# Constant products in TensorE's waits, and a last stage that transposes X ahead of the end

### Which function is being tuned?

```python
def _L0_conv_ref(...):      # cluster, then a small MLP on concat(feature, up)
    ...
    up = up @ upfc_w.T + upfc_b
    up_map = jnp.broadcast_to(up[:, :, None, None], (N, C, H, W))
    h = jax.nn.relu(conv2d(jnp.concatenate([feature, up_map], axis=1), t1_w, t1_b, 0))
    return jax.nn.relu(conv2d(h, t2_w, t2_b, 0))
def _L0_ffn_ref(...):       # top-k tokens per image by a router, gelu MLP on those
    weights = (jnp.einsum('bsd,do->bso', x, wr) + br)[..., 0]
    ...
def _L1_conv_ref(...):      # gate s per image and channel
    ori_y = bands.mean(axis=(3, 4))
    a1 = jax.nn.sigmoid(jnp.einsum('bkc,oc->bko', ori_y, w_enc) + b_enc)
    ...
    s = jax.nn.sigmoid(jnp.maximum(y @ w1.T, 0.0) @ w2.T)
    return x * s[:, :, None, None]
def _L3_ffn_ref(...):       # two of 8 experts per image
    logits = jnp.mean(x, axis=1) @ Wr + br
    routing_weights = jax.nn.softmax(logits, axis=-1)
    scale = jnp.where(expected_loads > capacity, capacity / expected_loads, 1.0)
    routing_weights = jax.nn.softmax(routing_weights * scale, axis=-1)
    top_w, top_i = jax.lax.top_k(rw_tok, K)
    ...
    out = jnp.einsum('ne,end->nd', w_dense, y).reshape(B, S, D)
    return _layer_norm(out + x, gamma, beta)
t = t + _L3_ffn_ref(_ln_t(t), ...)
x = _from_tokens(t, x)
```

### What was edited?

It adds constant products (`keep_clock`) at eleven places in the front (layer 0 and the gate of layer 1, and ahead of layer 1's experts) and in the last stage, and changes three counts. ScalarE gets a dummy exponential during the last convolution. In the last feed-forward X is transposed to channel-major during the router's waits, and ScalarE copies it to XIN with beta added; at the end the normalised tokens are transposed straight from `tok_tmp`, and VectorE computes gamma times the transposed tile plus XIN into XIN, which is stored. The additions of beta on GpSimd and ScalarE's last copies are gone. VectorE picks weights before it copies the biases, reads the packed choices half as often, and takes the statistics of the first two groups later, behind the next picks.

```diff
...
-        gam = sb("gam", [P, C], region="last")
-        bet = sb("bet", [P, C], region="last")
+        gam = sb("gam", [P, 1], region="last")
+        bet = sb("bet", [P, 1], region="last")
...
             last.then_inc(m["u_fc"].sem, 1)
+            keep_clock(pe, 1, 2)
             pe.wait_ge(*m["u_upv"](1))
...
             hidden(1)
+            keep_clock(pe, 0, 2)
             for g in range(G + 1):
...
                     pe.wait_ge(*m["x1"](G - 2))
-                    keep_clock(pe, 7, 11)
+                    keep_clock(pe, 7, 14)
                     pe.wait_ge(*m["x1"](G))
+                    keep_clock(pe, 7, 8)
                     pe.wait_ge(*m["t_h"](G))
...
                     outp(g)
+                if g == G:
+                    keep_clock(pe, 2, 8)
                 if g >= 1:
...
                 if b % BG == 0:
+                    keep_clock(pe, 2, (12, 8, 8, 4)[b // BG])
                     if b // BG < G - 1:
...
             last.then_inc(m["v_ori_ps"].sem, 1)
+            keep_clock(pe, 2, 2)
             pe.wait_ge(*m["v_ori"](1))
...
             prep_tensor(pe)
+            keep_clock(pe, 0, 6)
             pe.wait_ge(*m["v_w"](1))
...
             pe.matmul(ps[0:C // 2, 2, 0:B], l1w1T[:, :], bs[3][:, :], start=True, stop=True).then_inc(m["v_h_ps"].sem, 1)
+            keep_clock(pe, 0, 1)
             pe.wait_ge(*m["v_h"](1))
             pe.matmul(ps[0:C, 3, 0:B], l1w2T[:, :], hq[:, :], start=True, stop=True).then_inc(m["v_s_ps"].sem, 1)
+            keep_clock(pe, 0, 1)
             pe.wait_ge(*m["v_s"](1))
...
                 last.then_inc(mm["lg_ps"].sem, 1)
-            keep_clock(pe, 2, 10)
+            keep_clock(pe, 2, 16)
             tr(0)
...
                     ln_norm(act, G - 1, m["q_rstd"], m["q_u"])
+                if g == 1:
+                    act.activation(silu_first[:, :], ones[:, 0:1], ACT.Exp)
...
-            wdma(sp, "i8", gam[:, :], a["L3_ffn_gamma"].unsqueeze(0).to_broadcast([P, C]))
-            wdma(sp, "i8", bet[:, :], a["L3_ffn_beta"].unsqueeze(0).to_broadcast([P, C]))
+            for h in range(2):
+                wdma(sp, "i8", gam[h * C:(h + 1) * C, :], a["L3_ffn_gamma"].unsqueeze(1))
+                wdma(sp, "i8", bet[h * C:(h + 1) * C, :], a["L3_ffn_beta"].unsqueeze(1))
             for h in range(2):
...
             wwait(pool, "i8")
-            pool.wait_ge(*m["i_fs"](G))
-            pool.wait_ge(*m["i_u"](G))
-            for g in range(G):
-                sl = slice(g * TG, (g + 1) * TG)
-                pool.tensor_tensor(X[:, sl, :], X[:, sl, :], bcm(bet[:, :], TG), ALU.add).then_inc(m["i_xb"].sem, 1)
             pool.wait_ge(*m["i_tr"](1))
+            held = {}
             def picks(i):
-                ids = pool.value_load(packed[0:1, i // 2:i // 2 + 1], min_val=0, max_val=E3 ** 8 - 1)
+                if i % 2 == 0:
+                    held[0] = pool.value_load(packed[0:1, i // 2:i // 2 + 1], min_val=0, max_val=E3 ** 8 - 1)
+                ids = held[0]
                 for n in range(4 * (i % 2), 4 * (i % 2) + 4):
...
         HB, SUM, BACK, I_BANK = (2, 3, 4, 5), (6, 1), (7, 0), (0, 1, 5, 6)
+        XTB, ZB = (7, 0, 1, 5), (2, 3, 4, 5)
...
             dve.tensor_copy(hotT[:, :, :].rearrange("p k b -> p (k b)"), tp[:, 0:2 * B])
-            dve.tensor_copy(dwT[:, :], tp[:, 2 * B:3 * B])
+            dve.tensor_copy(dwT[:, :], tp[:, 2 * B:3 * B]).then_inc(m["i_hot"].sem, 1)
             pairs = ps[:, 2, P:P + 4 * B].rearrange("p (n v) -> p n v", v=2)
...
             dve.tensor_copy(wsel[:, :], pairs[:, :, 1]).then_inc(m["i_tr"].sem, 1)
-            dve.wait_ge(*m["i_bc_ps"](1))
-            dve.tensor_copy(b1u[:, :, :].rearrange("p k b -> p (k b)"), ps[:, 3, 0:2 * B])
-            dve.tensor_copy(b2u[:, :], ps[:, 3, 2 * B:2 * B + B // 2]).then_inc(m["i_ready"].sem, 1)
-            dve.wait_ge(*m["i_ready"](1))
-            dve.sem_inc(m["i_z"].sem, 2)
+            held = {}
...
-                ids = dve.value_load(packed[0:1, i // 2:i // 2 + 1], min_val=0, max_val=E3 ** 8 - 1)
+                if i % 2 == 0:
+                    held[0] = dve.value_load(packed[0:1, i // 2:i // 2 + 1], min_val=0, max_val=E3 ** 8 - 1)
+                ids = held[0]
                 for k in range(2):
...
+            def znorm(g):
+                dve.wait_ge(*m["z_rstd"](g + 1))
+                dve.wait_ge(s_ot, g - 1)
+                for t in range(Z_BY_DVE[g]):
+                    tt = g * TG + t
+                    last = dve.tensor_scalar(tok_tmp[g % 2][:, t, :], U[:, tt, :], rstd[:, tt:tt + 1], nmr[:, tt:tt + 1], ALU.mult, ALU.add)
+                last.then_inc(m["z_v"].sem, 1)
             def zout(g):
-                sl = slice(g * TG, (g + 1) * TG)
-                xc = tok_tmp[g % 2][:, :, :]
-                ln_norm_vector(dve, g, m["z_rstd"], m["z_u"], src=U, dst=tok_tmp[g % 2], by_dve=Z_BY_DVE[g])
-                vlink(dve.tensor_tensor(xc, xc, bcm(gam[:, :], TG), ALU.mult))
-                dve.wait_ge(*m["i_xb"](g + 1))
-                dve.tensor_tensor(X[:, sl, :], X[:, sl, :], xc, ALU.add).then_inc(m["x8"].sem, 1)
-            for i in range(3):
-                picks(i)
+                dve.wait_ge(*m["i_xt"](g + 1))
+                dve.wait_ge(s_ot, g + 1)
+                xt = XIN[:, 2 * g:2 * g + 2, :].rearrange("p q s -> p (q s)")
+                dve.scalar_tensor_tensor(xt, ps[:, ZB[g], :], gam[:, :], xt, ALU.mult, ALU.add).then_inc(s_oc, 1)
+            picks(0)
+            dve.wait_ge(*m["i_bc_ps"](1))
+            dve.tensor_copy(b1u[:, :, :].rearrange("p k b -> p (k b)"), ps[:, 0, 0:2 * B])
+            dve.tensor_copy(b2u[:, :], ps[:, 0, 2 * B:2 * B + B // 2]).then_inc(m["i_ready"].sem, 1)
+            dve.wait_ge(*m["i_ready"](1))
+            dve.sem_inc(m["i_z"].sem, 2)
+            picks(1)
+            picks(2)
             for i in range(NCHUNK):
...
                     picks(i + 3)
+                if i in (2, 4):
+                    zstats(i // 2 - 1)
                 finish(i)
-                if i % 2 == 1:
+                if i in (5, 7):
                     zstats(i // 2)
-            for g in range(G):
-                zout(g)
+            zout(0)
+            znorm(2)
+            zout(1)
+            zout(2)
+            znorm(3)
+            zout(3)
...
             act.activation(im[2][:, :], im[1][:, :], ACT.Exp, accum_out=i1[0][:, :]).then_inc(m["i_e2"].sem, 1)
+            for g in range(G):
+                act.wait_ge(*m["i_xt_ps"](g + 1))
+                act.activation(XIN[:, 2 * g:2 * g + 2, :].rearrange("p q s -> p (q s)"), ps[:, XTB[g], :], ACT.Identity,
+                               bias=bet[:, :]).then_inc(m["i_xt"].sem, 1)
             act.wait_ge(*m["i_w"](1))
...
             for g in (2, 3):
-                act.wait_ge(*m["x8"](g - 1))
+                act.wait_ge(s_ot, g - 1)
                 ln_norm(act, g, m["z_rstd"], m["z_u"], src=U, dst=tok_tmp[g % 2], by_dve=Z_BY_DVE[g])
...
             pe.matmul(ps[0:B, 3, 0:E3], mean8[:, :], wr_8[:, :], start=True, stop=True).then_inc(m["i_lg_ps"].sem, 1)
+            def x_transposes(g):
+                pe.wait_ge(*m["x7"](G))
+                pe.wait_ge(*m["i_ft"](G))
+                for i in range(4):
+                    t = g * TG + 2 * i
+                    last = pe.transpose(ps[:, XTB[g], i * P:(i + 1) * P], X[:, t:t + 2, :].rearrange("p t c -> p (t c)"), ident[:, :])
+                last.then_inc(m["i_xt_ps"].sem, 1)
+            x_transposes(0)
+            x_transposes(1)
+            keep_clock(pe, 4, 2)
             pe.wait_ge(*m["i_rw"](1))
             pe.matmul(ps[0:B, 3, 0:E3], load_part[:, :], im[3][:, :], start=True, stop=True).then_inc(m["i_ld_ps"].sem, 1)
-            keep_clock(pe, 4, 12)
+            x_transposes(2)
+            x_transposes(3)
+            keep_clock(pe, 4, 16)
             pe.wait_ge(*m["i_top"](1))
...
                       stop=True).then_inc(m["i_tr_ps"].sem, 1)
-            pe.wait_ge(*m["i_tr"](1))
-            pe.matmul(ps[:, 3, 0:2 * B], b1_8[:, :], hotT[:, :, :].rearrange("p k b -> p (k b)"), start=True, stop=True)
+            pe.wait_ge(*m["i_xt"](2))
+            pe.wait_ge(*m["i_hot"](1))
+            pe.matmul(ps[:, 0, 0:2 * B], b1_8[:, :], hotT[:, :, :].rearrange("p k b -> p (k b)"), start=True, stop=True)
             dv = dwT[:, :].rearrange("p (q r) -> p r q", r=2)
             for r in range(2):
-                last = pe.matmul(ps[r * C:(r + 1) * C, 3, 2 * B:2 * B + B // 2], b2_8[:, :], dv[:, r, :], start=True, stop=True)
+                last = pe.matmul(ps[r * C:(r + 1) * C, 0, 2 * B:2 * B + B // 2], b2_8[:, :], dv[:, r, :], start=True, stop=True)
             last.then_inc(m["i_bc_ps"].sem, 1)
             keep_clock(pe, 4, 4)
-            pe.wait_ge(*m["i_ready"](1))
-            pe.wait_ge(*m["i_ft"](G))
+            pe.wait_ge(*m["i_xt"](G))
             pe.sem_inc(m["i_y_ps"].sem, 8)
...
                     k, r = n // 2, n % 2
```

(43 more changed lines are left out.)

### Where does the old version spend its time?

The page is one execution under the profiler, slowest core; times in us unless marked ns, Lnnn a source line. Parts: engine busy times, 40 slices in busy tenths (PEclk is TensorE's granted clock), DMA queues, the critical chain, the costliest instruction groups (busy, mean ns, idle before and its releaser), DMA issues.

```text
span 613.9 us, 10229 instructions
## 1 busy us (share of the span) xinstructions
PE 560.7 (91%) x3448; PEld 288.5 (47%) x3448; DVE 410.5 (67%) x1198; ACT 309.9 (50%) x561; POOL 281.1 (46%) x372
## 2 busy tenths in 40 slices
PE   7889795698999999999999999999999999997883
PEld 6576432593333333333334669834333333477642
DVE  5743769577689886876876756676797343547466
ACT  4324764527434363353355645475555555335584
POOL 6600632335344366599597500553263424326253
PEclk9998898569999999999999998999999999998796
DMA  4730000032533524523530100052552330000002
GB/s 125 128 62 2 2 1 0 2 69 76 123 86 92 114 69 100 115 70 87 116 72 1 35 1 1 2 130 65 115 109 69 68 70 1 2 1 1 2 2 69
DMA packets 33044, 34.61 MB, mean 56 GB/s; under 512 B 11304, under 2 KB 20544, under 8 KB 32928
## 3 DMA queue, kind: packets, MB, share of 16 engines
q1 hardware_dynamic: 32992, 33.95, 24.5%
HBM read 32.50 MB, written 1.44 MB: 55 GB/s over the span
## 4 chain that ended last, share of the span: by engine, by line
PE 71%; DVE 16%; POOL 6%; ACT 3%; issue 3%; DVEq 0%; POOLq 0%; ACTq 0%
PE ps L2715 9%; PE ps L2705 8%; PE ps L1989 8%; PE ps L1981 8%; PE ps L2059 8%; DVE ST L489 3%; PE ps L2843 3%; PE ps L2429 3%; PE ps L423 3%; PE ps L765 2%; PE ps L3153 2%; POOL out_acc L1584 1%; DVE tk L1091 1%; PE ps L2375 1%; PE ps L2405 1%
## 5 line engine op out<-in xcount | busy, mean ns | idle before, releaser
L1584 POOL TENSOR_TENSOR out_acc<-out_acc,tok_tmp 128x512 f32<-128x512 f32 x88 | 113.5, 1290 | 136.0 <-DVE tok_tmp L2582 71.0
L1912 ACT ACTIVATE act_pair<-ps 128x1024 f32<-128x1024 f32 x64 | 65.4, 1023 | 102.3 <-PE ps L1981 102.3
L1981 PE MATMUL ps<-tokP,w_raw 64*128 64x512 f32 x256 | 69.3, 618 | 0.3 <-ACT act_pair L1912 0.3
L2705 PE MATMUL ps<-tokP,w 64*128 64x512 f32 x256 | 63.9, 616 | 0.4 <-ACT hid_four L2647 0.4
L1989 PE MATMUL ps<-tokP,w_raw 64*128 64x512 f32 x256 | 62.8, 602 | 1.2 <-DVE hid_four L1804 1.2
L1810 DVE TENSOR_TENSOR tok_tmp<-ps,disp_all 128x512 f32<-128x512 f32 x60 | 41.3, 689 | 27.6 <-PE ps L2059 18.4
L2647 ACT ACTIVATE hid_four<-ps,b 128x1024 f32<-128x1024 f32 x32 | 34.0, 1110 | 28.6 <-PE ps L2705 28.6
L509 POOL TENSOR_TENSOR nmean<-mean2x,neghalf 128x8 f32<-128x8 f32 x21 | 5.1, 244 | 90.9 <-DVE var L496 90.8
L2582 DVE SCALAR_TENSOR_TENSOR tok_tmp<-ps,b,disp_all 128x512 f32<-128x512 f32 x28 | 21.0, 750 | 37.7 <-PE ps L2715 34.5
L2647 ACT ACTIVATE tok_split<-ps,b 128x1024 f32<-128x1024 f32 x32 | 33.9, 1109 | 22.6 <-PE ps L2705 22.6
L1804 DVE TENSOR_TENSOR hid_four<-act_pair,ps 128x1024 f32<-128x1024 f32 x32 | 38.9, 1215 | 8.8 <-PE ps L1989 6.0
(11 more groups left out here) (462 smaller groups left out, 1061.4 us busy)
## 6 DMA issues: line engine op xcount, KB each, us to landing
disp_all<-disp_dram SPq DMA_DIRECT2D x44, 512.0 KB, 6.5
w_raw<-in_L_ffn_w SPq DMA_DIRECT2D x4, 512.0 KB, 9.4
disp_all<-disp_dram SPq DMA_DIRECT2D x4, 384.0 KB, 5.2
XIN<-in_x SPq DMA_DIRECT2D x4, 256.0 KB, 3.7
w_raw<-in_L_ffn_W SPq DMA_DIRECT2D x2, 512.0 KB, 6.2
out<-XIN SPq DMA_DIRECT2D x4, 256.0 KB, 2.2
fc_raw<-in_L_conv_upfc_w SPq DMA_DIRECT2D x1, 512.0 KB, 4.6
w<-in_L_ffn_w SPq DMA_DIRECT2D x1, 512.0 KB, 10.0
```

What stands on the lines that cost most here:

```text
L1584: pool.tensor_tensor(out_acc[i % 2][:, :], out_acc[i % 2][:, :], weighed[p % 2], ALU.add).then_inc(mm["acc"].sem, 1)
L1912: act.activation(act_pair[n % 2][:, :], ps[:, 0:2, :].rearrange("p r s -> p (r s)"), ACT.Silu).then_inc(mm["act"].sem, 1)
L1981: last = pe.matmul(ps[:, r, :], w12_raw[half(r), 0, e, :], tokP[half(r), i * CHUNK:(i + 1) * CHUNK], start=True, stop=True)
L2705: last = pe.matmul(ps[:, 2 * h + r, :], w1_6[half(r), e, h * P:(h + 1) * P], tokP[half(r), i * CHUNK:(i + 1) * CHUNK], start=True, stop=True)
```

### How long did it take before?

| what | value |
| --- | --- |
| time, median of 3 runs | 617.1 us (615.71 to 617.62) |
| the profiled execution's own time | 615.75 us |
| its span | 613.9 us |
| TensorE busy | 560.7 us (91%) |
| VectorE / ScalarE / GpSimd busy | 410.5 / 309.9 / 281.1 us |
| share of the chain that ended last: TensorE / VectorE | 71% / 16% |
| mean granted TensorE clock | 0.946 |

### Faster or slower?

Run time went down by 0.82%.

| what | before | after |
| --- | --- | --- |
| time, median | 617.36 us (615.71 to 618.27, 4 runs) | 611.41 us (610.97 to 611.81, 4 runs) |
| ratio after to before | | 0.9918, 95% interval 0.9896 to 0.9939 |
| the profiled execution's own time, and its span | 615.75 us, 613.9 us | 611.81 us, 609.7 us |
| mean granted TensorE clock | 0.946 | 0.975 |

The account below looks back on a forecast made before the run. The prediction saw the chain held by TensorE at half clock and by waits on other engines; 3 + 1.5 + 1.3 + 2 + 1.5 + 2.5 = 11.8 us, taken as 11 off 617.1, gave 606.0 us, range 600.0 to 611.5.

Parts of the forecast that it names:

- Gate of layer 1: Ahead of layer 1's experts: half of the gate products' time goes (3.5 us), of which 3 us count.
- constants in the waits would hold the clock: Gate of layer 1: constant products keep TensorE's clock up, so half of the 32 gate products' 7.08 us goes.
- the added constants would cost nothing beyond their waits: Gate of layer 1: implied, as the 11.8 us sum has no cost term for the added constants.
- a case in which the clock stays at half everywhere: Slower case, chance 0.03: 16 constants cost 2.6 us more, the last router's about 4, other waits 3; near 620 us.
- Head and router of layer 0: Conv head and layer 0's router: added constants give 1.5 us together.
- Table load: Last layer: the exponential's table load (1.28 us) leaves the chain, done during the convolution before; 1.3 us in the sum.
- Picks and first pass of the last experts: Last experts: statistics behind the picks give 2 us; picking before bias copies and a faster first pass give 1.5.
- Picking ahead of the bias copies: Last experts: picking weights before the bias copies gives 1.5 us together with a faster first pass.
- the faster first pass: Last experts: a faster first pass gives 1.5 us together with picking before the bias copies.
- moving the statistics behind the picks: Last experts: statistics delay the picks, which hold TensorE up; moving two groups behind the picks gives an estimated 2 us.
- End: End of kernel: transposes follow the last norm at once and VectorE's scaled sum replaces ScalarE's copy; about 2.5 us.

Follow-up runs that it names:

- the fifth: The changed kernel with GpSimd's rstd one pick later and ScalarE's norms of the first two groups cut from 16 tiles to 4; 607.17 us, ratio 0.9838.

### Why was the prediction right in its direction and wrong in its size?

The forecast was 11 us less; measured were about 5 (ratio 0.9918). **The gain comes from the last stage's router and end (1.5 and 3.5 us in the profiles) and from layer 0's head and router (3.0). What is missing was lost in two places: at the gate of layer 1 (1.2 lost, 3 forecast), where constant products held TensorE longer than the waits that they filled, and in the last experts (0.1 lost, 3.5 forecast), where the first pass stayed at half clock and ScalarE's norms held up the chunks, whatever other wait was taken away.** With the last stage's part of the change alone the kernel has a ratio of 0.9924 to the one before, with the front's part alone 0.9961.

1. *Gate of layer 1, forecast 3 us less, lost 1.2.* Two steps failed: that constants in the waits would hold the clock, so that half of the 32 gate products' 7.08 us would go, and that the added constants would cost nothing beyond their waits, as the sum has no term for them. The granted clock fell between 114 and 116 us, with TensorE busy for 1.84 of these 2 us, and was 0.50 until 120 with TensorE busy throughout; it was back at 1.00 from 122 to 124 and at 0.50 again from 126 to 132; so the gate products took 4.93 us, 2.2 less and not 3.5. Six constants ahead of the gate held the next product for 1.5 us, as what it waited for was done at 120.12 us and it started at 121.65. The 16 constants behind the gate took 5.76 us where ten had taken 4.32, which eats 1.4 of the 2.2, and they kept TensorE until 133.5 us, 1.8 us after the data for the expert transposes was there. With 0.3 us lost ahead of the six, this adds up to about the 1.2. The kernel before already had such a tail of 1.7 us, with its data ready at 132.73 (131.29 and 1.44):

```profile
130.23 4.39 PE L423 MATMUL ps<-ones 128*128 128x128 f32 x20
131.29 1.44 ACT L1893 ACTIVATE U<-X,nmr,rstd 128x64 f32<-128x64 f32 x4 [6.61 <-POOL nmr L512]
...
134.45 0.60 PE L1955 MATMUL ps<-ident,U 128*128 128x128 f32 x4
```

On the way through the other engines the faster clock was worth 0.8 us: only the first group's products release VectorE's first sum, and from the first gate product to that sum it took 2.72 us before (123.22 to 125.94) and 1.95 after (122.98 to 124.93). With the six constants taken out and six instead of 16 left behind the gate, the gate products ran at half clock throughout (7.09 us); yet the transposes followed their data within 0.2 us and came 2.0 us earlier than in the changed kernel, and that kernel had a ratio of 0.9870 to the one before. So the constants, not the clock, cost the time there. From layer 0's last part to the expert transposes four of the five profiles with this front took 36.3 us, against 35.1 before. In the fifth the clock happened to stay full up to the gate, and it took 33.9: 1.3 us gained and not 3, as the constants behind the gate again ended 1.8 us after the data. Without that tail it would be about 3 (1.3 and 1.8), an estimate from these marks, which no run tried. That constants can outlast their wait at half clock was seen beforehand, but only as a case in which the clock stays at half everywhere.

2. *Head and router of layer 0, forecast 1.5 us less, measured 3.0.* The mechanism was right: the granted clock went from 0.50 to 1.00 between 56 and 60 us, and four router products from 1.82 to 0.97 us. The size was too small because the head, at half clock too, was hardly counted: three groups of its products on the chain took 1.18, 1.13 and 1.06 us before and 0.67, 0.66 and 0.60 after.

3. *Table load, forecast 1.3 us, measured 1.5, in part by luck.* From the first transposes of the last feed-forward to the packed choice of experts it took 14.8 us before and 13.3 after. The load is gone from the chain, but it had held the exponential by only 0.6 us: the maximum that the exponential needs was there at 562.00 us, and it started at 562.67, behind the load (561.38 to 562.67); after, it starts 0.04 us behind the maximum. Another 0.9 us came from what the forecast did not mention. A step of VectorE right behind the exponential took 1.15 us before and ended at 564.44, as GpSimd's additions of beta did (564.42):

```profile
559.49 4.93 POOL L2903 TENSOR_TENSOR X<-X,bet 128x512 f32<-128x512 f32 x4 [1.68 <-ACT U L534]
...
563.29 1.15 DVE L2953 TENSOR_SCALAR im<-im,i 16x8 f32<-16x8 f32 x1
```

The change takes these additions away, and the step takes 0.22 us. It takes 1.16 in the kernel with the front's part alone, which keeps the additions, and 0.22 in every other kernel measured here, none of which has them; that they held it up is read from these times, as no run changed them alone. The Trainium skill (ScalarE: Activation LUTs, What ACT_TABLE_LOAD costs) gives 1283 ns for the load and 1380 ns more for a drain; the trace agrees with the first (1.28 us) and shows no second part, as the exponential starts 0.01 us behind the load; the measurement decides here.

4. *Picks and first pass of the last experts, forecast 3.5 us less, measured 0.1 lost.* Three steps failed here. Picking ahead of the bias copies brought the first expert product only 0.4 us forward: it now waits for ScalarE, which waits for the biases behind the picks, and TensorE sits idle for 1.50 us. Second, the faster first pass did not come. It ran at half clock before (granted 0.50 or 0.51 from 572 to 578 us) and after (0.50 from 574 to 578), and the clock rose later: the 16 products took 4.29 us instead of 3.95 and the eight behind them 1.83 instead of 1.01, 1.1 us more for the pass. In the kernel with the front's part alone, whose last stage is the old one, the pass took longer still (6.3 us, for 5.0 before and 6.0 after), so this loss is not shown to come from the change, and what sets the clock there stays open. Third, moving the statistics behind the picks was to give 2 us. Behind the first pass the stretch to the last variance took 22.5 us before and 21.9 after, 0.6 less; with the statistics back in their place it took 21.5, so the move gave nothing. TensorE's 1.9 us of waits for picks were real, but most of each was the reading of the choice (0.91 us from a variance to the next pick, and 0.28 without a reading), which the change halves anyway. Behind the waits ScalarE holds up the last chunks: with GpSimd's rstd after the picks, that stretch took 21.9 us with all of ScalarE's 16 norms there and 20.1 with 12 of them left out.

5. *End, forecast 2.5 us, measured 3.5.* The mechanism was right: the last transposes start 0.2 us behind the norm instead of 2.7, which is the 2.5 that was forecast. What was not counted is the clock, which was 1.00 behind the added constants and 0.50 before (the four transposes take 0.63 us, 1.13 before), and that the last norm itself starts 2.6 us behind the last variance instead of 3.3.

The terms that came out larger than forecast sum to 2.7 us more, those of the gate and of the last experts to 7.8 us less; what remains of the forecast's 11.8 us in the parts of this pair of profiles is 6.7. The runs as a whole show about 5, with an interval from 3.8 to 6.4 (0.61% to 1.04% of 617 us).

### What carries over to other kernels?

Products that keep the clock up are themselves work, and the next real product stands behind them: count each at the duration that it has at half clock (0.43 to 0.48 us here, ten in 4.32 and six in 2.86; at full clock 0.22, four in 0.89), and let them end before the wait that they fill does, at either clock. Follow two paths to the next start, TensorE's own queue and the chain through the other engines from the first group's result: the later one sets the time, and at the gate it was the queue, before and after. Before taking a wait from an engine, ask which engine sets the pace behind it. And look at what an instruction off the chain may be holding up: taking GpSimd's additions of beta away was worth as much as 0.9 us by these traces.

### What did the runs show of the hardware?

The clock falls in a stretch in which TensorE has no gap. In layer 2, 32 products of one column each (64x1, 3.66 us before and 4.45 after) follow a stretch at full clock, and TensorE is busy throughout; behind them, in every profile here, the granted clock is 0.5 or near it for some microseconds. How long that lasts differs from execution to execution, in code that no kernel here changed. Windows of the kernel before, and of the one after (stretch, length, TensorE busy, granted clock, DMA share, GB/s):

```profile
376.00:378.00 2.00, 2.00 (x13) 0.64 0.00 0
...
380.00:382.00 2.00, 2.00 (x15) 1.00 0.00 0
```

```profile
376.00:378.00 2.00, 2.00 (x10) 0.50 0.00 0
...
380.00:382.00 2.00, 2.00 (x9) 0.69 0.00 0
```

From the first sum into X in layer 1's experts to the first in layer 2 it took 182.5 us before and 184.2 after; of the six other kernels measured, all with the same code there, one took 184.2 and five 182.5 or 182.6. So 1.7 us of the difference between two single profiles can be chance there, and the start of layer 0 shifts as well (first sum into X between 59.7 and 62.3 us with the same front). So terms of one microsecond are read from marks inside a stretch, not from the ends of two spans.
